# Expert order by row count, and plain gathers for the last four ranks, in a two-layer mixture-of-experts kernel

**Profiler page.** The page is one execution under the profiler, slowest core; times in us unless marked ns, Lnnn a source line. Parts: engine busy times, 40 slices in busy tenths (PEclk is TensorE's granted clock), DMA queues, the critical chain, the costliest instruction groups (busy, mean ns, idle before and its releaser), DMA issues.

```text
span 1055.0 us, 21664 instructions
## 1 busy us (share of the span) xinstructions
PE 840.2 (80%) x6226; PEld 725.7 (69%) x6226; DVE 491.9 (47%) x1691; ACT 383.2 (36%) x1374; POOL 411.1 (39%) x401
## 2 busy tenths in 40 slices
PE   5899999899999998899998998599989998900000
PEld 4788887699999976667766666488878987800000
DVE  3666665412211236787787865265444444400002
ACT  1222222311111156565655552156556655500000
POOL 3100000111111111566666556400213078888886
PEclk9899999799999999999999999799999999955555
DMA  8466777799999839722222225577889999965556
GB/s 249 160 238 244 254 269 269 260 299 329 323 328 331 289 94 292 246 88 92 89 90 86 89 81 170 176 222 240 254 265 277 279 268 290 275 103 73 70 85 124
DMA packets 179377, 217.90 MB, mean 207 GB/s; under 512 B 13904, under 2 KB 164688, under 8 KB 179280
## 3 DMA queue, kind: packets, MB, share of 16 engines
q1 hardware_dynamic: 123408, 143.31, 42.0%
q0 software_dynamic: 25344, 44.06, 18.0%
q10 hardware_dynamic: 30528, 29.37, 8.2%
HBM read 126.64 MB, written 90.05 MB: 205 GB/s over the span
## 4 chain that ended last, share of the span: by engine, by line
PE 57%; issue 16%; DVE 10%; DMA 5%; ACT 4%; POOL 4%; POOLq 2%; DVEq 1%; SPq 1%; another core or an unknown queue 0%; ACTq 0%
PE PS L786 11%; PE PS L1034 5%; PE PS L1041 5%; PE PS L796 5%; DMA Q<-queue 4%; PE PS L654 3%; PE PS L672 3%; PE PS L865 3%; PE PS L1022 3%; PE PS L875 3%; ACT R L1238 2%; PE PS L912 2%; POOL Q L1974 2%; PE PS L632 2%; DVE nmax L1576 2%
## 5 line engine op out<-in xcount | busy, mean ns | idle before, releaser
L1974 POOL DMA_INDIRECT Q<-routed,slot x112 | 173.8, 1552 | 63.9 <-issue 32.7
L1923 POOL DMA_INDIRECT queue<-Q,slot x128 | 125.7, 982 | 86.4 <-DVE nmax L1576 53.6
L1034 PEld LDWEIGHTS PS<-Q 128*128 128x128 f32 x768 | 116.8, 195 | 24.4 <-issue 9.3
L1238 ACT ACTIVATE R<-PS,nmax 128x154 f32<-128x154 f32 x256 | 108.3, 547 | 56.5 <-DVE nmax L1576 46.1
L1034 PE MATMUL PS<-Q 128*128 128x128 f32 x768 | 120.5, 280 | 9.9 <-DVE Q L1763 5.2
L786 PEld LDWEIGHTS PS<-R 128*128 128x128 f32 x992 | 115.2, 192 | 4.3 <-issue 2.6
L786 PE MATMUL PS<-R 128*128 128x128 f32 x992 | 116.2, 275 | 1.3 <-ACT R L1200 1.1
L1763 DVE COPY Q<-R 128x256 f32 x192 | 58.2, 304 | 126.1 <-PE PS L1041 86.4
L1041 PE MATMUL PS<-R,Q 128*128 x384 | 116.3, 386 | 0.0
L1307 ACT ACTIVATE Q<-PS 128x128 f32<-128x128 f32 x192 | 53.5, 279 | 99.9 <-PE PS L1041 77.7
L1022 PE MATMUL PS<-ident,Q 128*128 128x128 f32 x384 | 76.9, 283 | 9.8 <-DMA Q<-queue 9.1
(11 more groups left out here) (281 smaller groups left out, 1588.3 us busy)
## 6 DMA issues: line engine op xcount, KB each, us to landing
R<-in_gate_up SPq DMA_DIRECT2D x31, 1024.0 KB
Q<-queue SPq DMA_DIRECT2D x192, 160.0 KB
routed<-pads SPq DMA_DIRECT2D x16, 1536.0 KB, 6.9
routed<-Q ACTq DMA_DIRECT2D x96, 256.0 KB
R<-in_down SPq DMA_DIRECT2D x31, 512.0 KB
queue<-pads SPq DMA_DIRECT2D x16, 640.0 KB, 3.3
R<-in_W_up SPq DMA_DIRECT2D x16, 512.0 KB
R<-in_W_down SPq DMA_DIRECT2D x8, 1024.0 KB
```

The lines of the kernel that those rows point to most:

```text
L1034: pe.matmul(up1_bank(j), w_now[:, j % BEHIND, c, :], x1T[:, j % BEHIND, c, :], start=(c == 0), stop=(c == KC - 1))
L1238: i = act.activation(prob[:, g % 2].rearrange("p (k h) -> p h k", h=HG)[:, h, :], src, ACT.Exp, bias=nmax2[:, g % 2, h:h + 1], accum_out=d ...
L1923: pool.indirect_dma_start(out=queue1, out_offset=bass.IndirectOffsetOnAxis(ap=slot1[:, t * TOP1 + k:t * TOP1 + k + 1], axis=0), in_=pay[:, ...
L1974: pool.indirect_dma_start(out=acc[:, t, :], out_offset=None, in_=routed1, in_offset=rows, compute_op=ALU.add).then_inc(S(f"acc_in{t}"), 16)
```

**Timings so far.**

| what | value |
|---|---|
| median of 3 runs | 1048.6 us (1046.49 to 1048.81) |
| the profiled execution | 1056.91 us |
| its span (first to last instruction) | 1055.0 us |
| PE busy | 840.2 us (80%) |
| POOL busy | 411.1 us (39%) |
| VectorE busy | 491.9 us (47%) |
| HBM read and written | 126.64 MB, 90.05 MB |

**Reference program.**

```
aff = xf @ centroids.T
biased = aff + expert_biases
_, idx = jax.lax.top_k(biased, TOP_K)
sel = jnp.take_along_axis(aff, idx, axis=1)
w = jax.nn.sigmoid(sel)
w = w / (jnp.sum(w, axis=-1, keepdims=True) + 1e-08)
cw = jnp.zeros((T, E), dtype=x.dtype).at[jnp.arange(T)[:, None], idx].add(w)
h = jax.nn.silu(jnp.einsum('td,edf->etf', xf, W_up))
y = jnp.einsum('etf,efd->etd', h, W_down)
routed = jnp.einsum('etd,te->td', y, cw)
return (shared + routed).reshape(B, S, D)
```

**Modification.** Experts are placed by row count, fullest first: a key of 64 x count + (63 - number) per expert is spread over all rows by a product with ones, compared with each expert's own key, and the resulting 0/1 matrix `ahead` takes the triangle's place in the running sum of tiles. Positions without rows name expert 63 instead of expert 0. Rows of `routed1` are held as 32768 minus the row, so that `max` sorts each token's places in ascending order of row; ranks are numbered from the earliest, 0 to 7, and stand rank by rank in `need1`. For ranks 4 to 7 `need1` is raised to the number of pairs that hold all tiles with rows.

Ranks 0 to 3 go into `acc` as before (the first plain, three adding). Ranks 4 to 7 are plain gathers into four areas in `R`, even token tiles over up weights and odd ones over down weights of experts that no longer occur behind the last tile with rows. Each still waits for the same token tile's gather of the rank before. VectorE adds the sum of ranks 0 to 3 to `X`, adds ranks 5 and 6 to rank 4's area (two instructions per rank, 128x2048 each), adds that to `X`, and last adds rank 7, tile by tile.

```diff
+    ADDED = 4
+    BIG = float(1 << 15)
...
-        Q = sb("Q", [P, 10944])
+        Q = sb("Q", [P, 11000])
...
-        tile_rows = q(NT, TOP1)
+        tile_rows = q(TOP1, NT)
+        size_diag, ahead = q(E1), q(E1 // 2).bitcast(F16)
...
+        def sum_part(r, odd):
+
+            at = odd * NUP + r * (NT // 2) * D
+            return R[:, at:at + NT // 2 * D]
+
+        def gathered(r, t):
+            return acc[:, t, :] if r < ADDED else sum_part(r - ADDED, t % 2)[:, t // 2 * D:(t // 2 + 1) * D]
...
+            pe.wait_ge(S("size_diag1"), nth("size_diag1", 1))
+            pe.matmul(bank(2)[0:E1, 0:E1], ones_e[:, :], size_diag[0:E1, :], start=True, stop=True).then_inc(S("key_row_ps"), 1)
             keep_clock(2)
             pe.wait_ge(S("tiles1"), nth("tiles1", 1))
-            pe.matmul(bank(1)[0:E1, 0:1], triinc[0:E1, 0:E1], tiles16[0:E1, 0:1], start=True, stop=True).then_inc(S("end1_ps"), 1)
+            pe.wait_ge(S("ahead1"), nth("ahead1", 1))
+            pe.matmul(bank(1)[0:E1, 0:1], ahead[0:E1, :], tiles16[0:E1, 0:1], start=True, stop=True).then_inc(S("end1_ps"), 1)
...
+                pe.wait_ge(S("end_rows"), nth("end_rows", 1))
+                pe.matmul(bank(2)[0:1, 3 * P:4 * P], end_col[0:E1, :], all_tiles[0:E1, :], start=True, stop=True).then_inc(S("end_row_ps"), 1)
...
+            dve.scalar_tensor_tensor(size_key[:, :], count, float(E1), tie[:, :], ALU.mult, ALU.add).then_inc(S("size_key1"), 1)
+            step("size_key1")
+            dve.tensor_scalar(size_diag[0:E1, :], ident[0:E1, 0:E1], size_key[:, :], None, ALU.mult).then_inc(S("size_diag1"), 1)
...
+            step("key_row_ps")
+            dve.tensor_scalar(ahead[0:E1, :], bank(2)[0:E1, 0:E1], size_key[:, :], None, ALU.is_le).then_inc(S("ahead1"), 1)
...
-            dve.tensor_copy(expert_of[:, :], bank(2)[0:1, 0:NX1]).then_inc(S("expert_of1"), 1)
+            dve.tensor_scalar(expert_of[:, :], bank(2)[0:1, 0:NX1], float(E1 - 1), None, ALU.add).then_inc(S("expert_of1"), 1)
...
+                dve.memset(all_tiles, 0.0).then_inc(S("all_zero"), 1)
+                step("all_zero")
+                dve.memset(all_tiles[0:E1, ADDED * NT:], 1.0).then_inc(S("all_tiles"), 1)
+                dve.tensor_scalar(end_col[0:E1, :], ntiles, float(P), None, ALU.mult).then_inc(S("end_rows"), 1)
...
-                dve.tensor_tensor(row(weight, t), row(weight, t), bank(2)[:, 0:E1], ALU.subtract).then_inc(S("moved1"), 1)
+                dve.tensor_tensor(row(weight, t), bank(2)[:, 0:E1], row(weight, t), ALU.subtract).then_inc(S("moved1"), 1)
...
-                dve.max(tile_rows[:, t], row(weight, t)).then_inc(S("best_rows1"), 1)
+                dve.max(tile_rows[:, :, t], row(weight, t)).then_inc(S("best_rows1"), 1)
...
-                dve.tensor_scalar(need1[:, :], bank(2)[0:1, 2 * P:3 * P], float(PAIR * P - 1), None, ALU.add).then_inc(S("need_up1"), 1)
+                dve.tensor_scalar(need_row[0:1, :], bank(2)[0:1, 2 * P:3 * P], -1.0, BIG, ALU.mult, ALU.add).then_inc(S("need_row1"), 1)
+                step("need_row1")
+                dve.tensor_tensor(need_row[0:1, :], need_row[0:1, :], bank(2)[0:1, 3 * P:4 * P], ALU.max).then_inc(S("need_max1"), 1)
+                step("need_max1")
+                dve.tensor_scalar(need1[:, :], need_row[0:1, :], float(PAIR * P - 1), None, ALU.add).then_inc(S("need_up1"), 1)
...
+            def sum_rank(r, odd):
+                for t in range(odd, NT, 2):
+                    dve.wait_ge(S(f"acc_in{t}"), nth(f"acc_in{t}", 16 * (r + 1)))
+                if r > ADDED + 1:
+                    dve.wait_ge(S("summed"), 2 * (r - ADDED - 2) + odd + 1)
+                dve.tensor_tensor(sum_part(0, odd), sum_part(0, odd), sum_part(r - ADDED, odd), ALU.add).then_inc(S("summed"), 1)
+
+            def into_x(r, t, name):
+                dve.scalar_tensor_tensor(X[:, t, :], gathered(r, t), rstd_all[:, t:t + 1], X[:, t, :], ALU.mult, ALU.add).then_inc(S(name), 1)
+
             for t in range(NT):
+                dve.wait_ge(S(f"acc_in{t}"), nth(f"acc_in{t}", 16 * ADDED))
+                into_x(0, t, "some_in")
+            for r in range(ADDED + 1, TOP1 - 1):
+                for odd in range(2):
+                    sum_rank(r, odd)
+            for t in range(NT):
+                dve.wait_ge(S("some_in"), t + 1)
+                dve.wait_ge(S("summed"), 2 * (TOP1 - ADDED - 3) + t % 2 + 1)
+                into_x(ADDED, t, "most_in")
+            for t in range(NT):
+                dve.wait_ge(S("most_in"), t + 1)
                 dve.wait_ge(S(f"acc_in{t}"), nth(f"acc_in{t}", 16 * TOP1))
-                dve.scalar_tensor_tensor(X[:, t, :], acc[:, t, :], rstd_all[:, t:t + 1], X[:, t, :], ALU.mult, ALU.add).then_inc(S("final"), 1)
+                into_x(TOP1 - 1, t, "final")
...
+            pool.iota(tie[:, :], pattern=[[0, 1]], base=E1 - 1, channel_multiplier=-1, allow_small_or_imprecise_dtypes=True).then_inc(S("pool_const1"), 1)
+            pool.memset(ones_e[:, :], 1.0).then_inc(S("pool_const1"), 1)
...
-            for k in reversed(range(TOP1)):
+            for r in range(TOP1):
                 for t in range(NT):
-                    i = t * TOP1 + k
+                    i = r * NT + t
                     need = pool.value_load(need1[0:1, i:i + 1], min_val=1, max_val=NX1 // PAIR)
                     pool.wait_ge(S("landed"), need)
                     pool.sem_inc(S("waited_pool"), 1)
+                    if r:
+                        pool.wait_ge(S(f"acc_in{t}"), nth(f"acc_in{t}", 16 * r))
                     rows = bass.IndirectOffsetOnAxis(ap=slot1[:, i:i + 1], axis=0)
-                    if k == TOP1 - 1:
-                        pool.indirect_dma_start(out=acc[:, t, :], out_offset=None, in_=routed1, in_offset=rows).then_inc(S(f"acc_in{t}"), 16)
+                    if 0 < r < ADDED:
+                        pool.indirect_dma_start(out=gathered(r, t), out_offset=None, in_=routed1, in_offset=rows,
+                                                compute_op=ALU.add).then_inc(S(f"acc_in{t}"), 16)
                     else:
-                        pool.wait_ge(S(f"acc_in{t}"), nth(f"acc_in{t}", 16 * (TOP1 - 1 - k)))
-                        pool.indirect_dma_start(out=acc[:, t, :], out_offset=None, in_=routed1, in_offset=rows,
-                                                compute_op=ALU.add).then_inc(S(f"acc_in{t}"), 16)
+                        pool.indirect_dma_start(out=gathered(r, t), out_offset=None, in_=routed1, in_offset=rows).then_inc(S(f"acc_in{t}"), 16)
```

More of the change, by code:

```diff
@@ L103, in build @@
             ("keys1_steps", ("key1", "sel_sum1", "slots1", "slot1")),
-            ("places1_psum", ("count1_ps", "end1_ps", "expert1_ps", "row1_ps")),
-            ("places1_steps", ("count1", "ntiles1", "tiles1", "start1", "began1", "active1", "origin1", "first1", "shift1",
+            ("places1_psum", ("count1_ps", "key_row_ps", "end1_ps", "expert1_ps", "row1_ps")),
+            ("places1_steps", ("count1", "size_key1", "size_diag1", "ntiles1", "tiles1", "ahead1", "start1", "began1", "active1", "origin1", "first1", "shift1",
                                "row1", "row_of1", "expert_of1")),
-            ("needs1_psum", ("begin_ps", "lastT_ps", "need_ps")),
-            ("needs1_steps", ("ones1", "begin_col", "begin_diag", "rows1", "last1")),
+            ("needs1_psum", ("begin_ps", "end_row_ps", "lastT_ps", "need_ps")),
+            ("needs1_steps", ("ones1", "begin_col", "begin_diag", "all_zero", "all_tiles", "end_rows", "rows1", "last1")),
             ("tile_rows_steps", ("moved1", "moved_sel1", "best_rows1")),
-            ("need_steps", ("need_up1", "need_of1")),
+            ("need_steps", ("need_row1", "need_max1", "need_up1", "need_of1")),
             ("route_psum", ("count_ps", "base_ps", "end_ps", "row_ps")),
@@ L222, in build @@
         begin_col = sb("begin_col", [E1, 1])
+        size_key = sb("size_key", [E1, 1])
+        tie = sb("tie", [E1, 1])
+        ones_e = sb("ones_e", [E1, E1])
         need1 = sb("need1", [1, P], I32)
@@ L313, in build @@
         x1T, w_now, h1T = q(BEHIND, KC, P), q(BEHIND, KC, F1), q(4, P)
-        tile_rows = q(NT, TOP1)
+        tile_rows = q(TOP1, NT)
+        size_diag, ahead = q(E1), q(E1 // 2).bitcast(F16)
         acc = q(NT, D)
-        active1, began1, row_at, ones1, begin_diag = (acc[:, i, 0:n] for i, n in enumerate((NX1, NX1, NX1, P, E1)))
+        active1, began1, row_at, ones1, begin_diag, all_tiles, end_col, need_row = (acc[:, i, 0:n] for i, n in enumerate((NX1, NX1, NX1, P, E1, P, 1, P)))
         PS = ctx.enter_context(nc.psum_tensor("PS", [P, 8, BANK], F32))
@@ L1782, in begins @@
                 dve.memset(ones1, 1.0).then_inc(S("ones1"), 1)
-                dve.tensor_scalar(begin_col[:, :], first, float(P), None, ALU.add).then_inc(S("begin_col"), 1)
+                dve.tensor_scalar(begin_col[:, :], first, float(P) + BIG, None, ALU.add).then_inc(S("begin_col"), 1)
                 step("begin_col")
```

(16 more changed lines are left out.)

4 lines of the change are left out of this document (2 added, 2 removed).

**Estimate beforehand.** POOL's backlog of gathers was taken to set the end. Last issue 984.6 plus 8.07 us gave a span of 992.7 against 1055.0; the 62.3 us less, off the 1048.6 median, gave 986 us, range 976 to 1008.

**Outcome.** New time over old: 0.952, so faster.

The changed kernel takes 995.0 us (median of 4 runs, 993.3 to 1005.3) against 1047.9 for the kernel before (4 runs): a ratio of 0.952, 95% interval 0.945 to 0.958. A second comparison, 6 runs against 11, gave 995.6 against 1045.5, 0.953 (0.950 to 0.955). So it is faster by 50 to 53 us; 986 was forecast, in a range of 976 to 1008. The time is inside, 9 us above the middle. The forecast sum of the span, 992.7 against 994.4 measured, is less good than it seems: two errors of more than 10 us in it stand against each other.

What follows compares the result with a forecast made beforehand.

Steps and rivals of the forecast that it cites:

- Ranks 0 to 3: POOL's first 64 gathers: only rank 0's ninth waits, for pair 43 at 802.2 us; POOL free at 901.4 us.
- Pair 82: Loop's last pair with rows, releasing ranks 4 to 7: 905.2 us, including 6.1 us slowdown beside adding gathers.
- Plain gathers in a long run: POOL's 64 gathers of ranks 4 to 7 go 1.26 us apart, last issue at 984.6 us.
- Rival 1: On POOL, 64 plain gathers in a row cost what adding ones do, 1.856 us: time 1024 us; chance 0.07.
- that rule: Trainium skill: VectorE instruction with two SBUF inputs and GpSimd one reading SBUF block each other: 9 to 24 us.
- the row: Kernel before's profile: POOL's last 14 issues, beside VectorE instructions reading two SBUF tensors, still take 1.55 us; hold nothing.
- rival 4: VectorE's four adds, 8.8 us in all, and first two passes hold POOL: 995 to 1010 us; chance 0.04.
- VectorE's tail: Behind the loop: adds 2.2 us, pass instructions 0.53; ends 988.6 us against 989.0 by last landing, so barely hides.
- The step from the span to the median: The profiled execution's 8.3 us over the kernel before's median is also taken off the forecast, giving 986 us.
- Rival 3: Expert order does nothing; rank 1's fourth gather still waits to 846.45 us: time 1011 us; chance 0.03.
- Rival 2: Transfers become the bound, pairs take 3.0 us from 802 on: time 1000, or 1009 with 1.4 us gathers; chance 0.12.
- Rival 5: Landings pace POOL, each gather waiting for the one 16 places earlier; at 2.4 us each, time 1058; chance 0.02.

**Why the prediction was right, and where its sum was wrong.**

**What bounds the kernel**: right. POOL's issues set the end in both kernels, and the loop's pairs only set when they may begin.

**Ranks 0 to 3**: right. The pairs listed for the new order show in the waits: rank 0 stands for pair 43 and hardly after. From the ninth gather to POOL being free it took 101.5 us (790.22 to 891.72), 99.2 by the forecast's prices; most of the difference is a short wait ahead of 850.90, 1.74 us of idle (rank 2's eleventh gather), where the forecast had none.

**Pair 82**: the slowdown was right, the clock time 10 us too late. From pair 43's release to pair 82's the forecast had 103.0 us (802.2 to 905.2), the trace 104.9. Pair 43 came 12 us earlier, since the loop did, as in the typical execution of the kernel before. Two readings on the way are off by little: by the earlier trace rows the ends of the waits are 2.3 to 3.2 us a pair apart, not 2.0 to 3.0, and the forecast's own terms put pair 82 of the kernel before at 898 (888.6 + 9.5 or 8.9), not 899.

**Plain gathers in a long run**: right, 1.252 us apart where nothing holds them. Rival 1 is out: 64 in a row take 79.3 and 79.7 us in the two kernels without VectorE's adds and passes beside them.

**The step that failed** is "By that rule the sum would be some 9 to 24 us higher; by the row, nothing. I go by the row." That put the hold of POOL by VectorE at nothing, and it cost 11.3 us: rival 4 came about. The row had been misread. These are lines of the kernel before, POOL's last issues and the final instructions of VectorE:

```profile
1028.37 1.55 POOL L1974 DMA_INDIRECT Q<-routed,slot  x1 [0.30 <-issue]
1028.54 0.49 DVE L1836 SCALAR_TENSOR_TENSOR X<-Q,rstd_all,X 128x256 f32<-128x256 f32 x1 [1.39 <-DMA Q<-routed,slot]
...
1030.23 1.55 POOL L1974 DMA_INDIRECT Q<-routed,slot  x1 [0.30 <-issue]
1030.45 0.48 DVE L1836 SCALAR_TENSOR_TENSOR X<-Q,rstd_all,X 128x256 f32<-128x256 f32 x1 [1.43 <-DMA Q<-routed,slot]
```

VectorE's instruction is released by a landing, POOL's issue by the one ahead of it, and both go at 1.85 us, so that each of the 14 instructions beside issues begins 0.10 to 0.31 us behind one (0.17 and 0.22 in these lines) and ends long before the next. No issue began while one ran. The row could not show a hold, and did not speak against it; the forecast should have given rival 4 far more than 0.04, since in the changed kernel an add is longer than the whole distance of two issues.

**VectorE's tail** hides, as forecast: adds at 2.25 us (4.49 / 2; 2.2 forecast), passes at 0.40 us an instruction (6.42 / 16; 0.53 forecast). Behind the last issue it takes 7.3 us, 8.07 forecast.

**The sum**: forecast 992.7 us of span, measured 994.4. Pair 82 came 10.1 us earlier, the plain run took 12.6 us more (11.3 long issues, the rest short gaps), the way from the last issue to the end 0.7 less: 1.8 together, and 1.7 by the spans. So the sum met the trace by luck: a hold that it had put at nothing happened to cost about what the late execution behind its clock times had added.

**The step from the span to the median** was the second that failed: "I take the same difference off the median". The 8.3 us between the profiled execution and the median were that execution's late loop, not something every execution has around it; the changed kernel's profiled execution took 996.2, 1.2 above its median. Against typical executions of the kernel before (spans 1042 and 1045) the gain is 48 to 51 us instead of 62.3, and the hold is most of what is missing: without it, with the sums in PSUM, spans of 980.1 and 981.7 came out, 60 to 65 us less.

Rival 3 is out, since the order alone brings 28 us. Rival 2 is out: pairs take 2.66 us and not 3.0 beside the stream, and plain gathers go 1.25 us apart where nothing holds them. Rival 5 is out too: the plain gathers landed 2.7 to 7.2 us after their issue, by the trace's own count for their line, where 20 were allowed.

**What to carry to other kernels.**

When work is taken off an engine that sets the end, look at what is put beside it: here VectorE's sums lay entirely beside POOL's issues, and still took back 11 us of the forecast 62 by holding the engine behind which they hid. A row that shows two engines undisturbed says so only for the order in which they started there; look at the starts before it is taken as evidence. And before one profiled execution's clock times are used as terms, compare its time with the median, and look for the stretch in which it lost the difference.

**What the runs showed of the hardware that I had not expected.**

POOL's making ready of a plain indirect DMA, 0.95 us undisturbed, stands still when it begins beside a long VectorE instruction between SBUF tensors, an add of two (2.25 us) or a copy of one (1.26 us). Beside adds of 128x2048 it takes 2.02 us, and one gather goes out per add; beside copies it takes 2.22 us, one per two copies. Beside adds it goes on when the add ends and is through 0.8 us later, and one that had begun 0.34 us before an add is not held. The adding form is held as well, 4.05 us instead of 1.55.

Short instructions hold it less: 1.04 us beside a 0.29 us copy of the loop, 1.10 beside a single 0.48 us instruction of the last pass. Instructions of 0.48 us one behind the other do anything from nothing (0.94) to 4.3 us (5.23). The last instructions of the kernel with the sums in PSUM, which have one operand there, leave no mark: four plain issues begin while one of them runs, and take 0.95 us each.
